# Attention and FFN block on 8 cores: LayerNorm statistics one tile ahead, two ways of transposing, first scores in half units, input loads held back

**Profile.** One profiled execution on the slowest core, in us unless ns is written; L12 is line 12 of the kernel. 1 busy time (PEld: TensorE's weight loads), 2 busy tenths in 40 slices (PEclk: granted clock), 3 DMA queues, 4 the chain that ended last, 5 costly groups with the idle time before them and its releaser, 6 DMA issues.

```text
span 781.0 us, 9231 instructions; the slowest of 8 cores (774.1 to 781.0 us)
## 1 busy us (share of the span) xinstructions
PE 738.2 (95%) x3712; PEld 359.9 (46%) x3712; DVE 259.8 (33%) x322; ACT 124.5 (16%) x194; POOL 18.9 (2%) x39
## 2 busy tenths in 40 slices
PE   1488899999999999999999999999999999999997
PEld 0234356456456654444444444444444444444443
DVE  5476602001002211164115611371127311641155
ACT  3355520320310011100111011101110011001100
POOL 4000000000000010000000000000000000000000
PEclk9999999999999999999999999999999999999999
DMA  8922300000040066052005110233005200000037
GB/s 224 288 42 42 55 1 1 0 2 1 1 92 18 1 91 125 1 108 54 1 1 97 31 34 1 44 65 55 1 3 105 55 1 0 1 1 1 0 143 288
DMA packets 24168, 40.46 MB, mean 52 GB/s; under 512 B 17712, under 2 KB 17712, under 8 KB 21824
## 3 DMA queue, kind: packets, MB, share of 16 engines
q0 software_dynamic: 4928, 27.30, 16.7%
q1 hardware_dynamic: 19200, 12.59, 5.8%
HBM read 46.17 MB, written 8.39 MB: 70 GB/s over the span
## 4 chain that ended last, share of the span: by engine, by line
PE 91%; DMA 5%; DVE 2%; issue 1%; ACT 0%; DVEq 0%; ACTq 0%; SPq 0%; POOLq 0%
PE ps L342 21%; PE ps L319 21%; PE ps L305 21%; PE ps L255 12%; PE ps L282 5%; PE ps L280 5%; PE ps L278 5%; DMA xnT<-xntok 4%; PE ps L244 1%; DVE st_bn L438 1%; DVE st_bn L440 1%; DMA x_sb<-x 0%; DVE xntok L455 0%; DVE ptile L468 0%; ACT ex_hd L402 0%
## 5 line engine op out<-in xcount | busy, mean ns | idle before, releaser
L319 PE MATMUL ps<-xnT,pT_gu 128*128 128x512 bf16 x768 | 173.6, 379 | 0.0
L305 PE MATMUL ps<-xnT,pT_gu 128*128 128x512 bf16 x768 | 173.6, 379 | 0.0
L342 PE MATMUL ps<-ex_hd 128*128 128x512 bf16 x768 | 166.7, 379 | 0.0
L524 DVE TENSOR_TENSOR ex_hd<-scr,ps 128x1024 bf16<-128x1024 f32 x48 | 58.6, 1221 | 279.8 <-ACT scr L428 279.8
L255 PE MATMUL ps<-pT_gu,xnT 128*128 128x512 bf16 x512 | 119.4, 391 | 14.3 <-DMA xnT<-xntok 9.0
L530 DVE SCALAR_TENSOR_TENSOR x_sb<-ps,x_sb 128x1024 f32<-128x1024 f32 x96 | 117.0, 1224 | 41.8 <-PE ps L342 41.8
L319 PEld LDWEIGHTS ps<-xnT,pT_gu 128*128 128x128 bf16 x768 | 75.2, 98 | 90.6
L342 PEld LDWEIGHTS ps<-ex_hd 128*128 128x128 bf16 x768 | 75.1, 98 | 90.6
L305 PEld LDWEIGHTS ps<-xnT,pT_gu 128*128 128x128 bf16 x768 | 75.1, 98 | 90.5
L428 ACT ACTIVATE scr<-ps 128x1024 f32<-128x1024 f32 x48 | 49.1, 1023 | 413.5 <-PE ps L319 413.4
L255 PEld LDWEIGHTS ps<-pT_gu,xnT 128*128 128x128 bf16 x512 | 50.1, 100 | 76.6 <-issue 23.5
(11 more groups left out here) (28 smaller groups left out, 125.5 us busy)
## 6 DMA issues: line engine op xcount, KB each, us to landing
x_sb<-x POOLq DMA_DIRECT2D x16, 512.0 KB, 16.6
o<-x_sb SPq DMA_DIRECT2D x16, 512.0 KB, 2.7
pT_gu<-wg POOLq DMA_DIRECT2D x6, 1024.0 KB, 9.2
pT_gu<-wu POOLq DMA_DIRECT2D x6, 1024.0 KB, 13.7
ex_hd<-wd POOLq DMA_DIRECT2D x6, 1024.0 KB, 8.3
xnT<-xntok SPq DMA_TRANSPOSE x16, 3.3
sb_id<-ident POOLq DMA_DIRECT2D x1, 32.0 KB, 3.3
```

The costliest lines, as they stand in the source:

```text
L305: te.matmul(gate[:, q * 512:(q + 1) * 512], wg_sl(b, dc, hcb), xnT_sl(dc, th * 1024 + q * 512, 512), start=(dc == 0), stop=(dc == NDC - 1))
L319: ins = te.matmul(up[:, q * 512:(q + 1) * 512], wu_sl(b, dc, hcb), xnT_sl(dc, th * 1024 + q * 512, 512), start=(dc == 0), stop=(dc == NDC ...
L342: ins = te.matmul(out[:, q * 512:(q + 1) * 512], hact_sl(hcb, tt * 128, 128), wd_sl(b, hcb, q * 512, 512), start=(hcb == 0), stop=(hcb == ...
L524: v.tensor_tensor(out=hact_sl(hcb, th * 1024, 1024), in0=e32_sl(idx), in1=unit2((2 * idx + 1) % 4), op=ALU.mult).then_inc(s_hact, 1)
```

**Old kernel.**

| | before |
|---|---|
| time, median of 3 runs | 783.2 us (782.93 to 783.71) |
| the profiled execution: its time, the span of its slowest core | 783.76 us, 781.0 us |
| PE, DVE, ACT busy over the span | 738.2 us (95%), 259.8 us, 124.5 us |
| last early score unit ends (start of attend) | 110.2 us into the span |
| PE, DVE, ACT busy in the windows from 0 to 110 us | 72.0 us, 59.5 us, 51.4 us |
| small instructions of ACT for one tile (L374, L377, L392, reading the sum of L385) | 0.29 + 0.20 + 0.19 + 0.19 us |
| share of PE in the chain that ended last | 91% |

**Reference program.**

```python
xn   = (x - mean(x)) / sqrt(var(x) + 1e-5)
logp = log_softmax(xn); p = exp(logp)
kl   = sum(p * logp)[:, None] - p @ logp.T
attn = softmax(-kl)                 # row constants cancel
h    = silu(xn @ wg.T / 127) * (xn @ wu.T / 127)
out  = x + attn @ xn + h @ wd.T / 127
```

**Change tried.**

- The statistics of tile k+1 are formed by DVE in step k, after xn of tile k; before, those of tile k came first in step k.
- xn of tiles 0 to 3 is transposed by PE, with ACT copying the result out of PSUM; tiles 4 to 15 still go through the DMA transpose.
- p of tiles 0 to 3 is still transposed by PE; p of tiles 4 to 15 now goes through a DMA transpose too, on the same queue as xn.
- The early score units (groups 0 and 1) cover 256 query tokens in place of 512. There are 64 of them, at most five a step, each run from the step after its keys are there and two after its second p tile; this gives 3, 1, 5 and 3 units in steps 3 to 6, five in each of steps 7 to 16, and 2 at the end. Their matmuls write 256 columns.
- The load of x tile t (t >= 4) waits until the statistics of tile t-4 are done.
- ACT runs one Ln before the first tile, so that the table of functions is loaded early.

Blank lines and the declarations of semaphores are left out.

```diff
 S127SQ = (1.0 / 127.0) ** 2
 EPS = 1e-5
-UNITS_AT = {
-    4: [(0, 0), (1, 0)], 5: [(2, 0), (3, 0)],
-    6: [(4, 0), (5, 0)], 7: [(6, 0), (7, 0)],
-    8: [(0, 1), (8, 0)], 9: [(1, 1), (9, 0)],
-    10: [(2, 1), (10, 0)], 11: [(3, 1), (11, 0)],
-    12: [(4, 1), (12, 0)], 13: [(5, 1), (13, 0)],
-    14: [(6, 1), (14, 0)], 15: [(7, 1), (15, 0)],
-    16: [(j, 1) for j in range(8, 16)],
-}
+EARLY = 4
+AHEAD = 4
+def score_units():
+    todo = [(j, t0, 2) for t0 in (0, 2, 4, 6) for j in range(NT)]
+    at = {}
+    for k in range(NT + 1):
+        ready = [u for u in todo if u[1] + 1 <= k - 2 and u[0] <= k - 1]
+        at[k] = ready[:UNITS_PER_TILE]
+        todo = [u for u in todo if u not in at[k]]
+    at[NT + 1] = todo
+    return at
+UNITS_PER_TILE = 5
+UNITS_AT = score_units()
 UNITS = [u for k in sorted(UNITS_AT) for u in UNITS_AT[k]]
 NEARLY = len(UNITS)
-UNITS += [(j, i) for i in (2, 3) for j in range(NT)]
-UNIT_NO = {u: n for n, u in enumerate(UNITS)}
+UNITS += [(j, t0, 4) for t0 in (8, 12) for j in range(NT)]
+SCORE_BANK = [(0, 1, 6, 7)[n % 4] if n < NEARLY else n % 2
+              for n in range(len(UNITS))]
+def score_before(n):
+    return max([m for m in range(n) if SCORE_BANK[m] == SCORE_BANK[n]],
+               default=-1)
+def last_unit(sg, keys=NT):
+    return max(n for n, (j, t0, _n) in enumerate(UNITS)
+               if t0 // 4 == sg and j < keys)
 def build_nc():
...
             return 2 + 3 * (ii % 2)
-        def score_bank(n):
-            return (0, 1, 6, 7)[n % 4] if n < NEARLY else n % 2
-        def score_before(n):
-            return n - 4 if n < NEARLY + 2 else n - 2
         def tr_p_bank(t):
             return (4 + t % 2) * 1024
+        def tr_xn_bank(t):
+            return (2 + t % 2) * 1024
         def dc_view(ap, t):
             return ap.rearrange("p (dc t) -> p dc t", dc=NDC)[
...
         @block.sync
         def _(sy):
-            for t in range(NT):
-                sy.wait_ge(s_xnc, t + 1)
-                sy.dma_start(
-                    out=dc_view(xnT[:, :], t), in_=xtok_sl(t, 0, D),
-                    transpose=True).then_inc(s_xnTd[t], 16)
+            for k in range(EARLY, NT + 1):
+                if k > EARLY:
+                    sy.wait_ge(s_pc, k)
+                    sy.dma_start(
+                        out=dc_view(pT_gu[:, :], k - 1),
+                        in_=p_sl(k - 1, 0, D),
+                        transpose=True).then_inc(s_pTd[k - 1], 16)
+                if k < NT:
+                    sy.wait_ge(s_xnc, k + 1)
+                    sy.dma_start(
+                        out=dc_view(xnT[:, :], k), in_=xtok_sl(k, 0, D),
+                        transpose=True).then_inc(s_xnTd[k], 16)
             for tt in range(NT):
                 sy.wait_ge(s_acc, (NBLK - 1) * NT + tt + 1)
                 sy.dma_start(out=o_r[:, tt, :], in_=xs(tt)).then_inc(s_out, 16)
...
             g.dma_start(out=xs(0), in_=x_r[:, 0, :]).then_inc(s_x[0], 16)
             g.dma_start(out=sb_id[:, :], in_=id_hbm[:, :]).then_inc(s_id, 16)
             for t in range(1, NT):
+                if t >= AHEAD:
+                    g.wait_ge(s_mv, t - AHEAD + 1)
                 g.dma_start(out=xs(t), in_=x_r[:, t, :]).then_inc(s_x[t], 16)
             for b in range(NBLK):
                 o = (b % 2) * 8192
...
                                        p_sl(t, dc * 128, 128), sb_id[:, :])
                 ins.then_inc(s_pTr, 1)
+            def transp_xn(t):
+                te.wait_ge(s_xnc, t + 1)
+                if t >= 2:
+                    te.wait_ge(s_xnTe, t - 1)
+                for dc in range(NDC):
+                    o = tr_xn_bank(t) + dc * 128
+                    ins = te.transpose(ps_bf[:, o:o + 128],
+                                       xtok_sl(t, dc * 128, 128), sb_id[:, :])
+                ins.then_inc(s_xnTr, 1)
             def score(n):
-                j, i = UNITS[n]
-                te.wait_ge(s_xnTd[j], 16)
-                te.wait_ge(s_pTe, 4 * i + 4)
+                j, t0, nt = UNITS[n]
+                if j < EARLY:
+                    te.wait_ge(s_xnTe, j + 1)
+                else:
+                    te.wait_ge(s_xnTd[j], 16)
+                if j == 0 and t0 < EARLY:
+                    te.wait_ge(s_pTe, t0 + nt)
+                elif j == 0:
+                    for t in range(t0, t0 + nt):
+                        te.wait_ge(s_pTd[t], 16)
                 if score_before(n) >= 0:
                     te.wait_ge(s_m1e, score_before(n) + 1)
                 for dc in range(NDC):
-                    ins = te.matmul(bank(score_bank(n)),
+                    ins = te.matmul(bank(SCORE_BANK[n], nt * 128),
                                     xnT_sl(dc, j * 128, 128),
-                                    pT_sl(dc, i * 512, 512),
+                                    pT_sl(dc, t0 * 128, nt * 128),
                                     start=(dc == 0), stop=(dc == NDC - 1))
                 ins.then_inc(s_m1, 1)
...
                 sg, isub = ii // 4, ii % 4
                 bk = att_bank(ii)
-                te.wait_ge(s_m1e, 1 + max(UNIT_NO[j, sg] for j in range(NT)))
+                te.wait_ge(s_m1e, 1 + last_unit(sg))
                 if ii >= 2:
                     te.wait_ge(s_ate, ii - 1)
                 if ii == 0:
-                    te.wait_ge(s_pTe, NT)
+                    te.wait_ge(s_pTe, EARLY)
+                    te.wait_ge(s_xnTe, EARLY)
                     te.wait_ge(s_const, 2)
                 if ii == 1:
...
             te.wait_ge(s_id, 16)
             n = 0
-            for k in range(NT + 1):
-                if k >= 1:
+            for k in sorted(UNITS_AT):
+                units = len(UNITS_AT[k])
+                for _u in range(units // 2):
+                    score(n)
+                    n += 1
+                if k < EARLY:
+                    transp_xn(k)
+                if 1 <= k <= EARLY:
                     transp_p(k - 1)
-                for _u in UNITS_AT.get(k, ()):
+                for _u in range(units - units // 2):
                     score(n)
                     n += 1
             for sg in range(NSG):
...
                 a.activation(st_nls[:, t:t + 1], st_rs[:, t:t + 1],
                              AF.Ln).then_inc(s_nls, 1)
+            def evac_xnT(t):
+                a.wait_ge(s_xnTr, t + 1)
+                a.activation(dc_view(xnT[:, :], t), tr_view(tr_xn_bank(t)),
+                             AF.Copy).then_inc(s_xnTe, 1)
             def evac_score(n):
-                j, i = UNITS[n]
+                j, t0, nt = UNITS[n]
+                sg = t0 // 4
                 a.wait_ge(s_m1, n + 1)
                 a.wait_ge(s_nls, j + 1)
-                if i >= 2 and j == 0:
-                    a.wait_ge(s_att, 4 * (i - 1))
-                a.activation(ex_sl(i, j, 0, 512), bank(score_bank(n)), AF.Exp,
+                if sg >= 2 and j == 0:
+                    a.wait_ge(s_att, 4 * (sg - 1))
+                a.activation(ex_sl(sg, j, t0 % 4 * 128, nt * 128),
+                             bank(SCORE_BANK[n], nt * 128), AF.Exp,
                              bias=st_nls[:, j:j + 1]).then_inc(s_m1e, 1)
             a.wait_ge(s_const, 2)
+            a.activation(st_warm[:, :], st_eps[:, :], AF.Ln,
+                         bias=st_eps[:, :])
             n = 0
-            for k in range(NT + 2):
+            for k in range(NT + 3):
+                late = len(UNITS_AT.get(k - 1, ()))
                 if k < NT:
                     rstd(k)
-                late = len(UNITS_AT.get(k - 1, ()))
-                if late:
+                for _u in range((late + 1) // 2):
                     evac_score(n)
                     n += 1
                 if k < NT:
                     exp_tile(k)
                 if 1 <= k <= NT:
                     neg_lse(k - 1)
-                for _u in range(late - 1):
+                for _u in range(late // 2):
                     evac_score(n)
                     n += 1
+                if k < EARLY:
+                    evac_xnT(k)
             while n < len(UNITS):
                 evac_score(n)
                 n += 1
...
                 v.reciprocal(st_rs[:, t:t + 1],
                              st_s[:, t:t + 1]).then_inc(s_rs, 1)
                 v.wait_ge(s_rs, t + 1)
-                if t >= 2:
+                if 2 <= t < EARLY + 2:
                     v.wait_ge(s_pTr, t - 1)
+                elif t >= EARLY + 2:
+                    v.wait_ge(s_pTd[t - 2], 16)
                 v.tensor_scalar(
                     out=p_sl(t, 0, D), in0=e32_sl(t),
                     scalar1=st_rs[:, t:t + 1], scalar2=None,
...
             v.memset(st_eps[:, :], EPS).then_inc(s_const, 1)
             v.memset(xntok[:, :].rearrange("p (t c) -> p t c", t=NT)[
                 :, :, D:XT], 1.0).then_inc(s_const, 1)
+            stats(0)
             for k in range(NT + 1):
-                if k < NT:
-                    stats(k)
```

(8 more changed lines are left out.)

**Outcome.** Run time went down by 1.5%.

The changed kernel takes 770.36 us (769.95 to 772.53) against 783.26 us (782.93 to 783.71): the ratio is 0.9848, interval 0.9824 to 0.9872, so about 12.9 us faster. Forecast were 763 us, 756 to 774 us.

What follows compares the result with a forecast made beforehand. The prediction took the stage before attend as the bound: late scores, then steps no engine gets much below 4.8 us. Ending near 89.5 instead of 110.2 us saves about 20 of 783.2 us: 763 us, 8 in 10 between 756 and 774.

Steps and rivals of the forecast that it cites:

- What this stage saves goes straight to the end: Stage before attend, ending at 110.2 us: PE is saturated behind it, so its saving, about 20 us, shortens the whole kernel.
- The second transpose sits 21.93 us behind the queued loads, so the scores begin at 35.5 us: Kernel before, early stage: PE waits for xnT behind the queued x loads, so scores start only at 35.5 us.
- Scores begin near 20 us: Early stage after the change: PE transposes the first tiles, loads no longer block them, and scores start near 20 us.
- With 4.6 us a step, step 7 starts near 36 us: Early stage: first steps of 4.6 us bring step 7 near 36 us, before ten steps of 4.9 us.
- forecast end of 89.5 us: End of the early score stage, given as near 88 to 90 us, against 110.2 us before.
- Two transposes and one load are 4.8 us of DMA a step: DMA in each step: 1.55 us per transpose, 1.7 us per x load; no step gets much below 4.8 us.
- Loads no longer block the transposes: Start of the early stage: x loads no longer block the first tiles, part of scores beginning near 20 us.
- The way to the other side that was named: Early stage: transposes and load one after another, 6.5 us a step, end near 111 us, 784 us; slower had chance 0.03.
- 4.2 us a step for ACT: ACT in each step: five half units of about 0.41 us, the tile's Exp and about 0.9 us of small work.

**Why the prediction held its range, and where it missed.**

**Main cause.** Three parts of the change, each measured, set the outcome. Two help: twelve transposes of p leave PE for the DMA transpose (6.5 us when taken back), and the new plan runs each score unit at least a step behind its key tile, so that PE stops less (7.0 us when the old plan is put back); both were measured with all loads of x issued at the start. The third works against them: the throttle, which holds the loads of x back, moves them into the time in which two DMA transposes a step also run. With the loads all issued at the start, and the rest of the change kept, the kernel takes 760.8 us (ratio to before 0.9732, interval 0.9702 to 0.9763) against 770.4 us with the throttle (0.9848, 0.9824 to 0.9872): the throttle costs 9.6 us, and the rest of the change brings about 21 us. The stage of the early score units, where all this happens, ends at 98.94 us in place of 110.80 us.

**"What this stage saves goes straight to the end": right.** The stage ended 11.9 us earlier, the span of the slowest core shrank by 12.4 us. The forecast took 110.2 us for the old end, as its view stopped at 110 us; it was 110.8 us.

**"The second transpose sits 21.93 us behind the queued loads, so the scores begin at 35.5 us": the wait is right, the start is not.** Before, the first score unit ran at 29.15 us and only the second waited until 35.54 us, so the late start was 6.4 us less late than the forecast had it:

```profile
29.15 3.30 PE L255 MATMUL ps<-pT_gu,xnT 128*128 128x512 bf16 x8 [1.62 <-DMA xnT<-xntok]
35.54 3.52 PE L255 MATMUL ps<-pT_gu,xnT 128*128 128x512 bf16 x8 [3.08 <-DMA xnT<-xntok]
```

Neither cure pays alone. Putting xn of tiles 0 to 3 on PE in the kernel before gave a ratio of 0.9991 (0.9980 to 1.0002), holding the loads back there gave 1.0025 (1.0007 to 1.0044). In the first case PE transposed xn ahead of p, DVE's statistics waited behind the copy of p, the first steps grew to more than 6 us, and the first unit ran at 35.1 us; in the second the waits for xnT moved to later tiles.

**"Scores begin near 20 us": right, but worth little.** The first half unit ran at 21.28 us. After four of them PE waited until 35.00 us, when tile 4 came from the crossbar, 6.63 us after its issue, and went on at half clock for 5.29 us. Full units, which start only at 30.1 us, took the same time without the throttle (761.1 against 760.8 us).

**"With 4.6 us a step, step 7 starts near 36 us": the step that missed by most.** PE came to the units of step 7 at 46.34 us, 10 us late, and the stage ended 9.4 us behind the forecast end of 89.5 us. Counted on PE, the whole miss lies ahead of step 7 (DVE began its step 7 at 42.2 us); from there the ten steps and two units took 52.6 us, and 53.5 us had been forecast. No term stood for PE waiting 5.90 us for tile 4 and then running 24 matmuls in 5.29 us where 2.6 us is the full rate. ACT reads the scores of these units ahead of its next Exp, and DVE needs the sum of that Exp, so the wait came back to DVE: it stood idle for 5.51 us, and the xn tiles 6 and 7 were 43.62 - 34.39 = 9.2 us apart. Without the throttle it is much the same (5.50 us for tile 4, xn tiles 6 and 7 8.8 us apart). The forecast's own terms also give less than its end: 36 + 10 * 4.9 + 1.7 = 86.7 us, where it said 88 to 90 us.

**"Two transposes and one load are 4.8 us of DMA a step": mis-sized where they overlap, and not what sets the step.** It added 1.55 us for a transpose and 1.7 us for a load, means over the early stage of before, where most loads and most transposes run apart. Between 28 and 66 us of the changed kernel they took 1.90 and 2.5 us, 2 * 1.90 + 2.5 = 6.3 us a step, overlaps counted. No step is that long because of it. The xn tiles written by DVE (start us) from tile 8 on, in the changed kernel, with one of its waits:

```profile
46.91 0.81 DVE L524 TENSOR_SCALAR xntok<-x_sb,st_mv,st_rstd 128x1024 bf16<-128x1024 f32 x1
...
52.47 0.81 DVE L524 TENSOR_SCALAR xntok<-x_sb,st_mv,st_rstd 128x1024 bf16<-128x1024 f32 x1
...
56.84 0.81 DVE L524 TENSOR_SCALAR xntok<-x_sb,st_mv,st_rstd 128x1024 bf16<-128x1024 f32 x1
...
65.67 0.16 DVE L532 RECIPROCAL st_rs<-st_s 128x1 f32<-128x1 f32 x1 [6.52 <-ACT scr L442]
...
67.44 0.81 DVE L524 TENSOR_SCALAR xntok<-x_sb,st_mv,st_rstd 128x1024 bf16<-128x1024 f32 x1 [0.31 <-issue]
...
85.70 0.81 DVE L524 TENSOR_SCALAR xntok<-x_sb,st_mv,st_rstd 128x1024 bf16<-128x1024 f32 x1
```

Tiles 8 to 11 are 5.6, 4.4 and 10.6 us apart. The long gap is the same chain as at tile 4: one transpose took 9.89 us, PE stopped and came back at the lower clock, ACT and then DVE waited. Tiles 11 to 15 are (85.70 - 67.44) / 4 = 4.6 us apart, with the last load issued at 59.71 us. Without the throttle tiles 8 to 15 are (75.92 - 45.90) / 7 = 4.3 us apart, which is the PE work of five half units:

```profile
45.90 0.81 DVE L524 TENSOR_SCALAR xntok<-x_sb,st_mv,st_rstd 128x1024 bf16<-128x1024 f32 x1
...
75.92 0.81 DVE L524 TENSOR_SCALAR xntok<-x_sb,st_mv,st_rstd 128x1024 bf16<-128x1024 f32 x1
```

So the mean of 5.1 us a step from step 7 on is close to the forecast 4.9 us, but by luck: it is PE's 4.4 us, plus single stops and slow matmuls. The kernel without the throttle ends the stage at 89.16 us, the forecast end, and that is luck too: PE comes to step 7 between 7 and 8 us late, and its steady steps are shorter than forecast. Of the 9.8 us between the two ends of the stage the two timelines of PE show 9.6 us: the first long stop ends 1.1 us later (35.00 against 33.92 us), three more stops of 1.68, 3.21 and 0.77 us, and 2.9 us of lower clock behind the second of these (9.89 us for 64 matmuls instead of 7.0).

**"Loads no longer block the transposes": wrong as a gain.** The throttle was taken to be on the helping side, with no price. What was missed is when the DMA engines are free: with the loads all issued at the start the engines were full from 10 to 30 us, in which the first four tiles go by PE and no unit waits for a DMA transpose; held back, seven of the sixteen loads (3.6 MB) meet the transposes.

The page "DMA: Bandwidth & Descriptors" of the Trainium skill, in "Queues, rings and completion order", says that each engine takes turns between the queues with work, one packet at a time. The trace of before agrees in kind: a transpose has 16896 / 16 = 1056 packets of about 250 bytes, a load 2336 / 16 = 146 packets of about 3.6 KB, so taking turns gives the loads nearly all the bytes, and tile 1's transpose took 21.93 us against 3.1 us for those that met no load. No run here separates turn-taking from other kinds of contention.

**The way to the other side that was named** (transposes and load one after another, 6.5 us a step, 784 us) had the right traffic but the wrong form. Loads and transposes do hinder each other, but not as an even 6.5 us a step: what cost the time were single late transposes (6.63 and 9.89 us to landing), the stops of PE behind them, and its lower clock.

**Where the 21 us come from.** Each taken back by itself, in the kernel without the throttle: p through PE again costs 6.5 us (767.3 us; PE has 12 * 0.45 = 5.4 us more transposes); the old plan of the units in full width costs 7.0 us (768.1 against 761.1 us); half units 0.3 us and statistics a tile ahead 1.1 us, neither clear of the intervals. In the old plan a unit needs the key tile of its own step, and PE, with the same matmuls, stops for 5.9 us in place of 1.1 us and runs 32 of them slowly. These sum to about 15 us. The other 6 us are not split: xn of the first tiles on PE and the warmed table were not taken back by themselves, and parts may give something only together. One such pair is seen: with xn of the first tiles on PE the first steps are 4.6 to 5.1 us long with statistics a tile ahead and 6.1 to 6.6 us without. What that pair is worth in the end is not shown: taking back the statistics, which lengthens these steps, cost only 1.1 us.

**What to carry to other kernels.**

A load is best issued when its queue would otherwise be idle, even if its data are needed much later: look at the share of the DMA engines stretch by stretch, and hold a transfer back only if what it disturbs is needed sooner than what it will meet later. When a stage misses its forecast, lay the forecast start of each step beside the measured one before blaming the length of a step: here most of the miss lay ahead of step 7. A late transfer costs more than its own wait, as the engine that waited comes back at a lower clock and the others wait behind it. To keep a busy engine fed from a chain of other engines, let its work lag the chain by a step and give every step as much of it as the step is long, so that it need not stop; cutting it finer did nothing here.

**What the runs showed of the hardware.**

- A DMA transpose of a tile of 128 x 1024 bf16 landed in 3.1 us alone and took 1.55 to 1.6 us of the 16 engines' time (without the throttle from 40 to 89 us: 62.1% of 49 us for 19 of them). Beside loads of 512 KB in 3.6 KB packets it took 1.90 us and landed at a median of 9.0 us (xn) and 6.4 us (p); the loads rose from 1.7 to 2.5 us. The two queues together show 111% there, so part of this is overlap.
- A stop of PE of 3.2 us, ahead of 58.44 us, was followed by a granted clock of 0.50 until about 64 us, and the stop of 5.90 us ahead of 35.00 us by one of 0.50 until about 40 us. The stop of 1.68 us ahead of 46.34 us had none in the windows there (1.00).
- ACT took 0.470 us for 128 x 256 out of PSUM with Exp, against 0.686 us for 128 x 512: halving the unit leaves 69% of the time. The forecast had estimated 0.41 us from 512 and 1024 columns, so its 4.2 us a step for ACT would be 4.5 us; ACT was not what set the step.
